# Channel sums of a LayerNorm-conv-FFN block: late groups summed one by one with four partial sums, group 1 summed on VectorE, weights loaded behind the pixels and cast on ScalarE

## The chip, the cores and the metric

One core of one Trainium2 chip runs the kernel. The metric is the device time of one execution in microseconds (us); the time given for a kernel is the median of several runs. The engines are TensorE (PE), VectorE (DVE), ScalarE (ACT), GpSimd (POOL) and SyncE (SP), each with its own instruction stream; they meet through semaphores. DMAs are issued by SP, ACT and POOL.

## What is computed

```python
x = x + conv(_ln_c(x))              # x: (8, 24, 64, 64) float32
t = to_tokens(x)                    # a token is one pixel with its 24 channels
t = t + ffn(_ln_t(t), W1, b1, W2, b2)
x = from_tokens(t)

def _ln_c(v, eps=1e-06):            # over the 24 channels of a pixel
    m = jnp.mean(v, axis=1, keepdims=True)
    s = jnp.var(v, axis=1, keepdims=True)
    return (v - m) / jnp.sqrt(s + eps)
def _qlinear(x, W, b):              # q_mul: 5 exponent and 2 mantissa bits, q_acc: 5 and 10
    y = q_acc(jnp.einsum('bsk,nk->bsn', q_mul(x), q_mul(W)))
    return q_acc(y + q_mul(b))
def ffn(x, W1, b1, W2, b2):         # 24 -> 96 -> 24 channels
    return _qlinear(jax.nn.relu(_qlinear(x, W1, b1)), W2, b2)
```

The "conv" multiplies each pixel by V/(V + 1e-6), where V counts visits that depend on a Sobel map of the channel mean. After a LayerNorm over the channels that mean is zero up to rounding, so V is a constant pattern (`share`) unless a test (`unevenness`, `flag`) finds the map uneven; the branch for that case is not taken here.

## The kernel before, in words

The pixels lie on 128 partitions and are cut into eight groups (`NG`) of 32 pixels per partition with 24 channels, 384 KB each. The groups form four units of 1, 1, 2 and 4 groups (`UNIT_SIZE`), which share the small statistics instructions.

For each group: the sum over the channels; `centre` (pixels less the mean); `square` on ScalarE; the sum of the squares on TensorE (`sum_squares`) and its end on VectorE (`take_var`); per unit, the standard deviations and gains (`first_std`, `inverse_std`, `conv_gain`, `second_std`, `second_inverse`, `second_norm`); `quantise` to 8-bit floats; then the network: `turn` (transpose on TensorE), `copy_turned` (ACT), three tiles of `first_layer` (PE), `round_hidden` (ACT), `bias_relu` and `quantise_hidden` (DVE), `second_layer` (PE), `round_ffn` (ACT), `second_bias` (DVE). The result of a group is the conv product (POOL or DVE), plus the pixels by an accumulating DMA from POOL, plus the output of the network, by DMA for groups 0 to 4 and on VectorE (`add_ffn`) for 5 to 7; SP stores it, and ACT the last half group.

The channel sums are made in three ways. Group 0 is reduced by VectorE straight from the pixels (`reduce_pixels`). Groups 1 to 3 are summed by TensorE with an identity as the weights: six f32 matmuls a group, each with four channels (128 columns), add up four partial sums in PSUM, and `take_sums` adds these four on VectorE. Groups 4 to 7 go through `sum_late_channels`: 24 matmuls, each with one channel of all four groups (also 128 columns), add up the whole sum, and VectorE only copies it. In the profile an f32 matmul is two records. `sum_late_channels` waits for all four groups to have landed.

Nothing schedules the kernel: each engine runs a list written out by hand (`first_groups` in each engine's block), which begins after `WARM` matmuls on zeros on TensorE; `keep_busy` puts three more such matmuls (`FILL`) into later places. The constants (identity, share, both weights, both biases) are one array `fixed`, loaded by two DMAs from ACT at the start while SP issues the eight groups of pixels. VectorE casts the identity to bf16 ahead of everything and the weights and biases behind the centring of group 1 (`cast_weights`).

## Time and profile before

| | |
|---|---|
| median of 3 runs | 68.5 us (67.98 to 68.86) |
| the profiled execution | 68.58 us |
| its span, first to last instruction | 66.7 us |
| busy in the span: TensorE, VectorE, ScalarE, GpSimd | 52.7, 55.5, 42.2, 22.4 us |
| moved by DMA | 12.07 MB |

The profile shows one execution. Times count from the first instruction of the span. L553, L565 and L583 are the matmuls of `sum_channels`, `sum_late_channels` and `sum_squares`; L782 is the copy of the late sums, L784 the reduce of partial sums, L793 `centre`, L800 `take_var`. Two neighbouring instructions of an engine overlap a little, so a start is worth more than an end.

### The profile page before, as it was taken

The page shows a single profiled execution, that of the slowest core. Times are in us where ns is not written, and L with a number is a line of the kernel's source. Part 1 is how long each engine was busy: PE and PEld are TensorE (multiplying, and loading weights), DVE is VectorE, ACT ScalarE, POOL GpSimd, SP SyncE. Part 2 cuts the span into 40 slices and gives each one's busy share as a digit, 9 for nine tenths or more (in the row PEclk, how much of TensorE's full clock was granted, in tenths as well). Part 3 has the DMA queues.
Part 4 walks back from the last instruction along what each step waited for, and adds up shares of the span by engine and source line. Part 5 has one row for each costly group of instructions (what it writes and reads, how often), then busy time and mean ns, then how long its engine had stood idle before and what let it go on. Part 6 is the DMA issues. An engine that isn't in the chain of part 4 may idle for free.

```text
span 66.7 us, 1369 instructions
## 1 busy us (share of the span) xinstructions
PE 52.7 (79%) x482; PEld 37.6 (56%) x486; DVE 55.5 (83%) x121; ACT 42.2 (63%) x60; POOL 22.4 (34%) x24
## 2 busy tenths in 40 slices
PE   2996999999999999997675969979998897570000
PEld 1343999999998999946121623826282734260000
DVE  2039598979799999899999999999999999999500
ACT  0800550751009999849999799999999997432000
POOL 2000000002879505600097989981534081000000
PEclk9999999999999999999999999999999999999855
DMA  0899998000009191997000896999997979997670
GB/s 0 234 380 407 418 418 345 0 10 0 0 9 197 30 203 33 173 178 135 0 0 0 160 203 138 206 328 216 208 317 181 254 278 302 208 290 260 243 260 16
DMA packets 4619, 12.07 MB, mean 181 GB/s; under 512 B 512, under 2 KB 896, under 8 KB 4608
## 3 DMA queue, kind: packets, MB, share of 16 engines
q0 software_dynamic: 1872, 5.11, 38.8%
q1 hardware_dynamic: 2304, 6.10, 24.1%
q10 hardware_dynamic: 432, 0.72, 3.0%
q8 instruction: 6, 0.10, 0.6%
q14 instruction: 5, 0.04, 0.2%
HBM read 3.67 MB, written 3.15 MB: 102 GB/s over the span
## 4 chain that ended last, share of the span: by engine, by line
ACT 28%; PE 24%; DVE 17%; issue 14%; DMA 7%; DVEq 2%; SPq 1%; ACTq 0%
ACT hidden_rounded L441 15%; PE ps_ffn L565 8%; DMA pixels<-in_x 7%; PE ps_ffn L553 6%; ACT packed_t L432 4%; ACT squares L410 4%; PE ps_hidden L583 4%; DVE hidden_act L862 4%; DVE hidden_q L871 3%; ACT ffn_rounded L451 3%; DVE ffn_out L879 3%; PE ps_ffn L583 2%; PE ps_ffn L638 2%; PE ps_hidden L616 2%; DVE packed L850 2%
## 5 line engine op out<-in xcount | busy, mean ns | idle before, releaser
L441 ACT ACTIVATE hidden_rounded<-ps_hidden 128x1024 f16<-128x1024 f32 x24 | 23.8, 1045 | 0.3 <-PE ps_hidden L616 0.3
L359 POOL TENSOR_TENSOR result<-centred,gain 128x768 f32<-128x768 f32 x5 | 9.1, 1826 | 21.4 <-DVE ps_values L841 15.4
L616 PE MATMUL ps_hidden<-packed_t,w1q 96*128 96x512 fp8e5 x48 | 13.9, 380 | 1.6 <-ACT packed_t L432 1.0
L862 DVE TENSOR_SCALAR hidden_act<-hidden_rounded,b1q 128x1024 f16<-128x1024 f16 x24 | 11.6, 482 | 0.2 <-ACT hidden_rounded L441 0.2
L410 ACT ACTIVATE squares<-centred 128x768 f32<-128x768 f32 (+1 forms) x9 | 6.6, 763 | 5.0 <-DVE centred L793 5.0
L638 PEld LDWEIGHTS ps_ffn<-w2q,hidden_q 128*128 128x128 fp8e5 x168 | 7.5, 98 | 3.9 <-DVE hidden_q L871 2.9
L347 POOL DMA_DIRECT2D result<-pixels x8 | 7.9, 982 | 4.8 <-DVE result L831 3.1
L638 PE MATMUL ps_ffn<-w2q,hidden_q 128*128 128x96 fp8e5 x168 | 8.3, 206 | 1.3 <-DVE hidden_q L871 1.1
L583 PE MATMUL ps_ffn<-squares,fixed 128*128 128x128 f32 x72 | 9.2, 277 | 0.0
L583 PEld LDWEIGHTS ps_ffn<-squares,fixed 128*128 128x128 f32 x72 | 8.7, 192 | 0.5
L871 DVE TENSOR_SCALAR hidden_q<-hidden_act 128x2048 uint16<-128x2048 uint16 (+1 forms) x16 | 8.9, 554 | 0.0
L432 ACT ACTIVATE packed_t<-ps_turned 96x512 bf16<-96x512 bf16 x8 | 5.0, 623 | 5.2 <-PE ps_turned L601 5.2
L353 POOL DMA_DIRECT2D result<-ffn_out x5 | 5.6, 1126 | 6.0 <-DVE ffn_out L879 6.0
L793 DVE SCALAR_TENSOR_TENSOR centred<-ps_values,pixels 128x768 f32<-128x768 f32 (+1 forms) x9 | 7.5, 863 | 0.1
L850 DVE TENSOR_TENSOR packed<-centred,ps_values 128x768 fp8e5<-128x768 f32 x8 | 7.3, 944 | 0.0
L616 PEld LDWEIGHTS ps_hidden<-packed_t,w1q 96*128 96x128 fp8e5 x48 | 3.6, 97 | 5.7 <-ACT packed_t L432 2.0
L451 ACT ACTIVATE ffn_rounded<-ps_ffn 128x768 f16<-128x768 f32 x7 | 5.8, 831 | 1.3 <-PE ps_ffn L638 1.3
L565 PE MATMUL ps_ffn<-pixels,fixed 128*128 128x128 f32 x48 | 5.5, 275 | 0.0
L565 PEld LDWEIGHTS ps_ffn<-pixels,fixed 128*128 128x128 f32 x48 | 5.4, 192 | 0.0
L741 PE MATMUL ps_ffn<-warm 128*128 128x512 bf16 x11 | 4.3, 568 | 1.2 <-DVE warm L1164 1.2
L651 PE MATMUL ps_ffn<-warm 128*128 128x512 bf16 x15 | 4.2, 380 | 0.9 <-ACT ffn_rounded L451 0.9
L553 PE MATMUL ps_ffn<-pixels,fixed 128*128 128x128 f32 x36 | 4.3, 277 | 0.6 <-DMA pixels<-in_x 0.6
(54 smaller groups left out, 54.2 us busy)
## 6 DMA issues: line engine op xcount, KB each, us to landing
pixels<-in_x SPq DMA_DIRECT2D x8, 384.0 KB, 6.4
result<-pixels POOLq DMA_DIRECT2D x8, 384.0 KB, 4.3
out<-result SPq DMA_DIRECT2D x7, 384.0 KB, 3.6
result<-ffn_out POOLq DMA_DIRECT2D x5, 384.0 KB, 4.7
fixed<-in_fixed ACTq DMA_DIRECT2D x1, 449.5 KB, 5.4
out<-result SPq DMA_DIRECT2D x1, 192.0 KB, 2.8
out<-result ACTq DMA_DIRECT2D x1, 192.0 KB, 3.7
fixed<-in_fixed ACTq DMA_DIRECT2D x1, 64.0 KB, 3.6
```

The costliest lines, as they stand in the source:

```text
L347: pool.dma_start(result[:, n], pixels[:, n], accum_op=ALU.add).then_inc(s.residual[n], 16)
L359: nc.gpsimd.tensor_tensor(result[:, n], centred[:, n], group_values(gain, n), ALU.mult).then_inc(s.conv_pool, 1)
L410: nc.scalar.activation(squares[:, n, lo * GPIX:hi * GPIX], centred[:, n, lo:hi, :].rearrange("p c s -> p (c s)"), ACT.Square).then_inc(squ ...
L441: nc.scalar.activation(hidden_rounded[:, i % HIDDEN_BUFS], ps_hidden[:, i % 2], ACT.Copy).then_inc(s.hidden_rounded, 1)
L553: last = nc.tensor.matmul(ps_channel[u][:, n - UNIT_START[u]], ident, pixels[:, n, c:c + CB, :], start=(c == 0), stop=(c == C - CB))
L565: last = nc.tensor.matmul(ps_late_channels, ident, pixels[:, 4:NG, c, :], start=(c == 0), stop=(c == C - 1))
L583: last = nc.tensor.matmul(ps_square[u][:, n - UNIT_START[u]], ident, squares[:, n, c * GPIX:(c + CB) * GPIX], start=(c == 0), stop=(c == C ...
L616: last = nc.tensor.matmul(ps_hidden[:, i % 2, b * BANK:(b + 1) * BANK], w1q[:, t * P:(t + 1) * P], packed_t[:, n % 2].bitcast(E5M2)[:, b:: ...
L638: last = nc.tensor.matmul(ffn_banks(n)[:, half, at * CQ:(at + 1) * CQ], hidden_q[:, n % 2, t, col * P:(col + 1) * P].bitcast(E5M2)[:, 0::2 ...
L850: nc.vector.tensor_tensor(packed[:, n % 2].rearrange("p j (c q) b -> p j c b q", q=Q), centred[:, n].rearrange("p c (j b q) -> p j c b q", ...
L862: nc.vector.tensor_scalar(hidden_act[:, n % 2, t], hidden_rounded[:, (n * TILES + t) % HIDDEN_BUFS], b1q[:, t:t + 1], 0.0, ALU.add, ALU.ma ...
L871: nc.vector.tensor_scalar(hidden_q[:, n % 2, lo:hi], hidden_act[:, n % 2, lo:hi].bitcast(U16), 1.0 / 256, None, ALU.mult).then_inc(s.hidde ...
```

## The change

It has these parts:

- Channel sums: group 1 is reduced by VectorE like group 0; groups 4 to 7 are summed by TensorE one by one with four partial sums each (`sum_channels`), each waiting for its own pixels only, and VectorE adds the four partial sums.
- Constants: the DMA of everything behind the share goes to SP, behind the pixels; the share has a DMA of its own on ACT, behind the load of the activation table. The identity, weights and biases are cast on ScalarE.
- `WARM` is 9 instead of 11.
- The hand-written orders change on all engines.

```diff
-SUM_SETS = [(0, 1), (1, 2), (2, 4), (4, 8)]
+SUM_SETS = [(2, 4), (4, 8)]
-WARM = 11
+WARM = 9
-        ps_channel = [None, partial_sums(ps_ffn[:, 0], 1), partial_sums(ps_ffn[:, 1], 2)]
-        ps_late_channels = ps_ffn[:, 0, 0:4 * GPIX]
+        ps_channel = [partial_sums(ps_ffn[:, 1], 2), partial_sums(ps_ffn[:, 0], 4)]
...
             for n in range(NG):
                 sp.dma_start(pixels[:, n], x[n]).then_inc(pixels_in[n], 16)
+            sp.dma_start(fixed[:, FIXED_AT["w1"]:], fixed_in[:, FIXED_AT["w1"]:]).then_inc(weights_in, 16)
...
-                pool.wait_ge(centred_vector, 6)
+                pool.wait_ge(sums_taken, 2)
                 conv(s, 1)
...
-                pool.wait_ge(s.hidden_q, 3)
+                pool.wait_ge(s.hidden_act, 6)
                 conv(s, 4)
...
+            def cast_weights():
+
+                act.wait_ge(weights_in, 16)
+                nc.scalar.activation(w1q[:], w1_in, ACT.Copy, saturate=False).then_inc(first_weights, 1)
+                nc.scalar.activation(b1e[:], b1_in, ACT.Copy, saturate=False).then_inc(biases_cast, 1)
+                nc.scalar.activation(b2e[:], b2_in, ACT.Copy, saturate=False).then_inc(biases_cast, 1)
+                nc.scalar.activation(w2q[:], w2_in, ACT.Copy, saturate=False).then_inc(second_weights, 1)
+                act.wait_ge(biases_cast, 2)
+                nc.scalar.activation(b1q[:], b1e[:], ACT.Copy).then_inc(first_bias, 1)
+                nc.scalar.activation(b2q[:], b2e[:], ACT.Copy).then_inc(second_bias_ready, 1)
...
             act.dma_start(fixed[:, 0:FIXED_AT["share"]], fixed_in[:, 0:FIXED_AT["share"]]).then_inc(ident_in, 16)
-            act.dma_start(fixed[:, FIXED_AT["share"]:], fixed_in[:, FIXED_AT["share"]:]).then_inc(weights_in, 16)
...
             nc.scalar.activation(table_warm[:], table_warm[:], ACT.Sqrt)
+            act.dma_start(fixed[:, FIXED_AT["share"]:FIXED_AT["w1"]],
+                          fixed_in[:, FIXED_AT["share"]:FIXED_AT["w1"]]).then_inc(share_in, 16)
+            act.wait_ge(ident_in, 16)
+            nc.scalar.activation(ident_bf[:], ident, ACT.Copy).then_inc(ident_cast, 1)
...
-            def sum_late_channels(part):
-
-                if part == 0:
-                    for n in range(4, NG):
-                        pe.wait_ge(pixels_in[n], 16)
-
-                    pe.wait_ge(sums_taken, 1)
-                for c in range(part * 6, (part + 1) * 6):
-                    last = nc.tensor.matmul(ps_late_channels, ident, pixels[:, 4:NG, c, :],
-                                            start=(c == 0), stop=(c == C - 1))
-                if part == 3:
-                    last.then_inc(sums_ready, 1)
-
...
-                dve.wait_ge(sums_ready, lo if hi == NG else hi - 1)
-                if hi == NG:
-                    nc.vector.tensor_copy(sums, ps_late_channels).then_inc(sums_taken, 1)
-                else:
-                    nc.vector.tensor_reduce(sums.rearrange("p (g s) -> p g s", s=GPIX),
-                                            ps_channel[i].rearrange("p g c s -> p g s c"),
-                                            AX_X, ALU.add).then_inc(sums_taken, 1)
+                dve.wait_ge(sums_ready, hi - SUM_SETS[0][0])
+                nc.vector.tensor_reduce(sums.rearrange("p (g s) -> p g s", s=GPIX),
+                                        ps_channel[i].rearrange("p g c s -> p g s c"),
+                                        AX_X, ALU.add).then_inc(sums_taken, 1)
...
             def first_groups(s):
                 reduce_pixels(0)
                 centre(0)
-                take_sums(1)
+                reduce_pixels(1)
                 centre(1)
-                cast_weights()
-                take_sums(2)
+                take_sums(0)
...
-            dve.wait_ge(ident_in, 16)
-            nc.vector.tensor_copy(ident_bf[:], ident).then_inc(ident_cast, 1)
```

The orders themselves are best read as lists. TensorE before, from its first instruction on (rows are matmuls; L553 sums channels of groups 1 to 3, L565 of groups 4 to 7, L583 sums squares, L601 turns a group, L616 is a tile of the first layer):

```order
L741 MATMUL ps_ffn<-warm 128x512 x11
L553 MATMUL ps_ffn<-pixels,fixed 128x128 x18
L583 MATMUL ps_hidden<-squares,fixed 128x128 x12
L565 MATMUL ps_ffn<-pixels,fixed 128x128 x24
L583 MATMUL ps_ffn<-squares,fixed 128x128 x6
L601 MATMUL ps_turned<-ident_bf,packed 96x128 x4
L583 MATMUL ps_ffn<-squares,fixed 128x128 x6
L616 MATMUL ps_hidden<-packed_t,w1q 128x512 x2
L601 MATMUL ps_turned<-ident_bf,packed 96x128 x4
L583 MATMUL ps_ffn<-squares,fixed 128x128 x6
```

TensorE after, the same place (L570 now sums the channels of groups 2, 3 and 4 to 7; L587, L605 and L620 are squares, turns and first layer):

```order
L744 MATMUL ps_ffn<-warm 128x512 x9
L570 MATMUL ps_ffn<-pixels,fixed 128x128 x12
L587 MATMUL ps_hidden<-squares,fixed 128x128 x12
L570 MATMUL ps_ffn<-pixels,fixed 128x128 x24
L605 MATMUL ps_turned<-ident_bf,packed 96x128 x4
L587 MATMUL ps_ffn<-squares,fixed 128x128 x6
L620 MATMUL ps_hidden<-packed_t,w1q 128x512 x2
L587 MATMUL ps_ffn<-squares,fixed 128x128 x6
L620 MATMUL ps_hidden<-packed_t,w1q 128x512 x2
L605 MATMUL ps_turned<-ident_bf,packed 96x128 x4
```

Two warm-up matmuls and the six of group 1 are gone; the first turn stands ahead of the squares of group 2, and a first layer ahead of the squares of group 3.

ScalarE after, from its first DMA on (L545 and L549 load identity and share, L552 casts the identity, L412 squares, L419 and L425 are the two square roots, L465 to L471 the six casts, L434 copies a turned group). Before, no cast stood here, two DMAs stood first, and the squares of groups 2 and 3 followed each other behind the first L419:

```order
L412 ACTIVATE squares<-centred 128x768
L419 ACTIVATE std<-square_sums,eps_c 128x32
L425 ACTIVATE std<-scaled_var,eps_t 128x32 x2
L465 ACTIVATE w1q<-fixed 96x384
L466 ACTIVATE b1e<-fixed 128x3
L467 ACTIVATE b2e<-fixed 128x96
L468 ACTIVATE w2q<-fixed 128x288
L470 ACTIVATE b1q<-b1e 128x3
L471 ACTIVATE b2q<-b2e 128x96
L412 ACTIVATE squares<-centred 128x768
L434 ACTIVATE packed_t<-ps_turned 96x512
```

The casts stand between the second square root of group 1 and the square of group 3, which is the last thing ahead of the first turned group.

VectorE after, from the late sums on (L774 adds partial sums, L783 centres, L790 takes a variance, L852 is `bias_relu`, L797 and L826 invert, L809 to L814 are `conv_gain`, L861 is `quantise_hidden`). Before, the first three rows were a COPY, the same three centrings and the same variance, and no L852 or L861 stood ahead of the gains:

```order
L774 TENSOR_REDUCE ps_values<-ps_ffn 128x128
L783 SCALAR_TENSOR_TENSOR centred<-ps_values,pixels 128x768 x3
L790 TENSOR_REDUCE square_sums<-ps_ffn 128x64
L852 TENSOR_SCALAR hidden_act<-hidden_rounded,b1q 128x1024
L783 SCALAR_TENSOR_TENSOR centred<-ps_values,pixels 128x768
L797 RECIPROCAL inv_std<-std 128x64
L852 TENSOR_SCALAR hidden_act<-hidden_rounded,b1q 128x1024
L809 TENSOR_TENSOR gain<-fixed,inv_std 128x64
L811 SCALAR_TENSOR_TENSOR scaled_once<-gain,square_sums 128x64
L814 SCALAR_TENSOR_TENSOR scaled_var<-gain,scaled_once 128x64
L861 TENSOR_SCALAR hidden_q<-hidden_act 128x2048
L826 RECIPROCAL inv_std<-std 128x64
```

Two bias steps and a hidden quantise have moved ahead of the second inverse. Further on, pairs of neighbours change places in the lists of PE, ACT and DVE (a `turn` or `copy_turned` earlier, `round_ffn` later, `unevenness` earlier).

## Rows read from the trace of the kernel before

**Rows 1.** The page: busy us and share of the span of each engine.
```profile
PE 52.7 (79%) x482; PEld 37.6 (56%) x486; DVE 55.5 (83%) x121; ACT 42.2 (63%) x60; POOL 22.4 (34%) x24
```
**Rows 2.** The chain that ended last: start us, us, what.
```profile
6.12 4.26 PE ps_ffn L553 x36
10.37 2.68 PE ps_hidden L583 x24
13.05 5.36 PE ps_ffn L565 x48
18.41 1.34 PE ps_ffn L583 x12
19.75 0.24 PE ps_turned L601 x4
```
**Rows 3.** Timeline of VectorE: start us, busy us, then the instruction and idle before.
```profile
4.56 1.46 DVE L773 TENSOR_REDUCE ps_values<-pixels 128x32 f32<-128x768 f32 x1
...
8.94 0.35 DVE L763 CAST w1q<-fixed 96x384 fp8e5<-96x384 f32 x1
...
9.93 0.21 DVE L768 CAST b2q<-b2e 128x96 f16<-128x96 fp8e5 x1
...
18.45 0.30 DVE L782 COPY ps_values<-ps_ffn 128x128 f32<-128x128 f32 x1 [0.53 <-PE ps_ffn L565]
18.78 2.69 DVE L793 SCALAR_TENSOR_TENSOR centred<-ps_values,pixels 128x768 f32<-128x768 f32 x3
21.41 0.42 DVE L800 TENSOR_REDUCE square_sums<-ps_ffn 128x64 f32<-128x256 f32 x1
...
27.32 0.49 DVE L862 TENSOR_SCALAR hidden_act<-hidden_rounded,b1q 128x1024 f16<-128x1024 f16 x1 [0.25 <-ACT hidden_rounded L441]
...
29.33 0.68 DVE L800 TENSOR_REDUCE square_sums<-ps_ffn 128x128 f32<-128x512 f32 x1
```
**Rows 4.** Stretches: length; PE, PEld, DVE, ACT, POOL busy; granted clock; DMA share, GB/s.
```profile
0.00:4.40 4.40, 3.17 (x8) 1.20 (x9) 0.37 (x3) 1.49 (x2) 0.34 (x6) 1.00 0.59 182
...
46.00:56.00 10.00, 8.93 (x96) 4.82 (x95) 9.90 (x23) 9.98 (x13) 3.91 (x4) 1.00 0.93 252
...
18.45:62.70 44.25, 36.08 (x363) 23.75 (x365) 43.22 (x87) 36.41 (x49) 20.22 (x17) 1.00 0.75 177
```
**Rows 5.** Loads of groups 0 and 1, then 2 and 3, with issue-to-landing times.
```profile
L327 SPq DMA_DIRECT2D pixels<-in_x x2: 383/404/426, 0.7 to 1.2; - x2
...
DMA to landing us min/median/max: 3.4/4.1/4.8
...
L327 SPq DMA_DIRECT2D pixels<-in_x x2: 424/428/432, 1.7 to 2.1; - x2
...
DMA to landing us min/median/max: 5.6/5.9/6.1
```
**Rows 6.** DMA issues: the constants behind the identity, KB, us to landing.
```profile
fixed<-in_fixed ACTq DMA_DIRECT2D x1, 449.5 KB, 5.4
```
**Rows 7.** Groups of instructions by form on ScalarE: busy us, mean ns, idle before.
```profile
L410 ACT ACTIVATE squares<-centred 128x768 f32<-128x768 f32 x7 | 5.6, 834 | 1.4 <-DVE centred L793 1.4
```
**Rows 8.** Timeline of TensorE, first layer and second turn: start us, us, instruction.
```profile
21.21 0.60 PE L616 MATMUL ps_hidden<-packed_t,w1q 96*128 96x512 fp8e5 x2
21.64 0.39 PE L601 MATMUL ps_turned<-ident_bf,packed 128*96 128x128 bf16 x4
```
**Rows 9.** Timeline of ScalarE around its long wait: start us, us, instruction, idle before.
```profile
15.25 0.32 ACT L423 ACTIVATE std<-scaled_var,eps_t 128x32 f32<-128x32 f32 x1 [0.96 <-DVE scaled_var L824]
20.01 0.59 ACT L432 ACTIVATE packed_t<-ps_turned 96x512 bf16<-96x512 bf16 x1 [4.45 <-PE ps_turned L601]
```
**Rows 10.** Warm-up matmuls: timeline row, then ns min/median/max, first and last start us.
```profile
1.23 4.26 PE L741 MATMUL ps_ffn<-warm 128*128 128x512 bf16 x11 [1.23 <-DVE warm L1164]
...
L741 PE MATMUL ps_ffn<-warm x3: 634/634/634, 3.3 to 4.2; 128*128 128x512 bf16 x3
...
L741 PE MATMUL ps_ffn<-warm x4: 379/409/634, 4.2 to 5.1; 128*128 128x512 bf16 x4
```

More of the change, by code:

```diff
@@ L476, in first_groups @@
                 square(2)
-                square(3)
                 first_std(1)
@@ L480, in first_groups @@
                 second_std(s, 1)
+                cast_weights()
+                square(3)
                 copy_turned(s, 0)
                 square(4)
+                round_hidden(s, 0, 0)
                 square(5)
                 first_std(2)
-                round_hidden(s, 0, 0)
+                round_hidden(s, 0, 1)
+                square(6)
+                square(7)
+                second_std(s, 2)
                 copy_turned(s, 1)
-                square(6)
-                second_std(s, 2)
-                round_hidden(s, 0, 1)
-                square(7)
                 round_hidden(s, 0, 2)
@@ L548, in sum_channels @@
             def sum_channels(n):
-                u = unit_of(n)
+                i = sum(n >= hi for lo, hi in SUM_SETS)
                 pe.wait_ge(pixels_in[n], 16)
                 for c in range(0, C, CB):
-                    last = nc.tensor.matmul(ps_channel[u][:, n - UNIT_START[u]], ident, pixels[:, n, c:c + CB, :],
+                    last = nc.tensor.matmul(ps_channel[i][:, n - SUM_SETS[i][0]], ident, pixels[:, n, c:c + CB, :],
                                             start=(c == 0), stop=(c == C - CB))
                 last.then_inc(sums_ready, 1)
-            def sum_late_channels(part):
-                if part == 0:
-                    for n in range(4, NG):
-                        pe.wait_ge(pixels_in[n], 16)
-                    pe.wait_ge(sums_taken, 1)
-                for c in range(part * 6, (part + 1) * 6):
-                    last = nc.tensor.matmul(ps_late_channels, ident, pixels[:, 4:NG, c, :],
-                                            start=(c == 0), stop=(c == C - 1))
-                if part == 3:
-                    last.then_inc(sums_ready, 1)
             def sum_squares(n):
@@ L720, in first_groups @@
                 first_layer(s, 5, 2)
+                turn(s, 7)
                 first_layer(s, 6, 0)
                 keep_busy(s, 4)
-                turn(s, 7)
                 second_layer(s, 4)
@@ L1087, in first_groups @@
                 take_var(2)
+                bias_relu(s, 0, 0)
                 centre(7)
                 inverse_std(2)
+                bias_relu(s, 0, 1)
                 conv_gain(s, 2)
-                bias_relu(s, 0, 0)
+                quantise_hidden(s, 0, 0, 2)
+                second_inverse(s, 2)
                 conv(s, 2)
-                second_inverse(s, 2)
-                conv(s, 3)
-                bias_relu(s, 0, 1)
-                second_norm(s, 2)
-                bias_relu(s, 0, 2)
-                quantise(s, 2)
-                quantise_hidden(s, 0, 0, 2)
-                take_var(3)
-                quantise_hidden(s, 0, 2, 3)
-                bias_relu(s, 1, 0)
+                bias_relu(s, 0, 2)
+                second_norm(s, 2)
+                quantise_hidden(s, 0, 2, 3)
+                quantise(s, 2)
+                bias_relu(s, 1, 0)
+                take_var(3)
+                conv(s, 3)
                 inverse_std(3)
```

61 lines of the change are left out of this document (27 added, 34 removed).

## Prediction, made before the changed kernel ran

> **What bounds the kernel now.** I read four views, from coarse to fine. The page first [rows 1]: VectorE is busy 83% of the span, TensorE 79%, ScalarE 63%. Two engines so close can't both be the bound all the way; one may hand over to the other, and I look for the place. The chain of waits shows it [rows 2]: after pixel group 1 has landed, the chain is TensorE alone and without a pause, 36 records of channel sums (4.26 us), 24 of squares (2.68), 48 of late channel sums (5.36), and then squares of group 2. The late sums end at 18.41 us. VectorE's timeline has the other side [rows 3]: it sits idle 0.53 us until they are ready, copies them out at 18.45, centres group 4 at 18.78, and from there it hardly stops. The table by stretches confirms it [rows 4]: from 18.45 to 62.70, 43.22 us of 44.25 are busy. The missing 1.03 us are spread; the one wait of some size is 0.25 us at 27.32 for ScalarE [rows 3].
>
> So what starts the first late centring (18.78) sets the end, as long as the work behind it stays the same and finds its partners on time. ScalarE is full in the later part too (9.98 of 10.00 us between 46 and 56) [rows 4]: it must not start later either.
>
> **What the change takes off TensorE.** One record is one of the two passes of an f32 matmul, 12 per group. Group 1 is no longer summed there: 12 records, 4.26/36 x 12 = 1.42 us by mean; without the end of the last record, by the steps of the squares (2.68/24 x 12), 1.34. I take 1.36, so 4.26 becomes 2.90 for groups 2 and 3. The late sums are cut otherwise, six matmuls a group with four channels each in place of 24 over all four groups, but that is 24 matmuls of 128 columns both times: 48 records, 5.36 us, no saving. They no longer need all four groups before the first one, but they start behind the squares, when these groups have landed anyway (steps of 0.97 us from group 3 at 8.2 put group 7 at 12.1, and the late sums began at 13.05) [rows 2, 5].
>
> **When TensorE can start.** Its first real work is now group 2, not 1. Before, group 1 landed 4.8 us after its issue at 1.18 (5.98), group 2 5.6 after 1.65 (7.25), group 3 6.1 after 2.1 (8.2) [rows 5]. The 449.5 KB of constants behind the identity were on the way at the same time, issued at 1.2 and landed 5.4 us later, at 6.6 [rows 6]. 385.5 KB of them now go behind the pixels on SyncE's queue, about the 384 KB of one group, and 64 KB stay ahead (the share). So once the constants had landed group n+1 should land when group n did: group 3 at 7.25 and, one step of 0.97 us less (from 7.25 to 8.2), group 2 at 6.25. With the 0.14 us from landing to first matmul (5.98 to 6.12) TensorE starts at about 6.35. The bounds: 6.12, when TensorE had group 1 behind nearly the same bytes (one group and the identity with the constants), and 6.45.
>
> TensorE then goes 6.35 + 2.90 + 2.68 + 5.36 = 17.29, against 18.41: **1.12 us earlier**. This holds if it finds the squares of group 1. VectorE now sums groups 0 and 1 itself (1.46 us each) [rows 3]. Group 0 landed at 0.74 + 3.4 = 4.14 [rows 5]; its sum began only at 4.56, behind the cast of the identity, which leaves VectorE. I take 4.25. A centring is 2.69/3 = 0.90 us [rows 3], and 1.0 for group 0, which has it in two halves. So the centring of group 0 ends at 4.25 + 1.46 + 1.0 = 6.71, the sum of group 1 at 8.17, its centring at 9.1, and its square on ScalarE (0.83) [rows 7] at 10.0. TensorE wants it at 6.35 + 2.90 + 1.34 = 10.59. That is 0.6 us of slack, so the 1.46 us added to VectorE lie beside TensorE's work. The six weight casts, from the first at 8.94 to the end of the last at 9.93 + 0.21 = 10.14, leave VectorE [rows 3]: 1.2 us that pay for most of it. VectorE then takes the sums of groups 2 and 3 when TensorE has them, at 6.35 + 2.90 = 9.25, against 10.37 at the end of those sums before [rows 2]. So its own chain moves up by the same 1.1 us and ends ahead of the late sums as it did, by the idle 0.53 us.
>
> **What the change adds on the way.** The late sums now come as four partial sums: a reduce of 128x512 to 128x128 instead of a copy. The same shape stands in the trace at 29.33: 0.68 us, against 0.30 for the copy [rows 3]. **0.38 us given back.** Centring of group 4 begins at 17.29 + 0.04 + 0.33 (18.45 to 18.78) + 0.38 = 18.04, 0.74 earlier.
>
> Next is the variance of groups 2 and 3. TensorE now does: turn group 0 (0.24) [rows 2], squares 2 (1.34), one first layer (21.21 to 21.64, 0.43) [rows 8], squares 3 (1.34), so 17.29 + 0.24 + 1.34 + 0.43 + 1.34 = 20.64, and 20.68 on VectorE. Before, no first layer stood ahead. VectorE gets there after 18.04 + 2.63 (18.78 to 21.41) = 20.67. So the added wait is nil, but by a hair, and this step is the one to look at: any time that TensorE loses here is lost. It starts at 20.68 instead of 21.41, 0.73 earlier.
>
> ScalarE takes the casts. It had nothing from 15.57 to 20.01 but the wait for the turned group [rows 9]. Its rows bound a cast: 0.32 us for 128x32 [rows 9] and 0.83 for 128x768 [rows 7]. The widest cast has 384 columns, half way, 0.56, and four of the six are small: 2 x 0.56 + 4 x 0.32 = 2.4 us, between 1.9 and (all at 0.56) 3.4. From 14.5 (15.57 less 1.1) 2.4 us give 16.9, and square 3 (0.83) 17.7. The turned group 0 comes at 17.53, so its copy (0.59) ends at 18.3; the first layer needs it at 17.29 + 0.24 + 1.34 = 18.87. At 3.4 us it would end at 19.3 and cost 0.4. I take nothing, and 0.4 as the other end. The weights land 0.97 us behind the last group of pixels, at 12.2, before anyone asks. The cast of the identity lies beside the warm-up matmuls.
>
> From 20.68 on all engines hold the same instructions as before in other places. The first bias step now stands ahead of the centring of group 7, the first hidden quantise ahead of the second inverse. What they wait for comes from ScalarE, and its own start (the turned group 0) moves from 20.01 to about 17.7, 2.3 us, further than VectorE's 0.73; so the hidden tiles are there. The 0.25 us wait at 27.32 [rows 3] should go. I cannot find another. GpSimd's multiply of group 4 waits for the sixth bias step instead of the third hidden quantise, which comes behind it in the new order too; it starts earlier, and so do the DMA additions and stores queued behind it on POOL and SP.
>
> Sum: 1.12 - 0.38 + 0.25 = **1.0 us less**. The profiled execution took 68.58 us with a span of 66.7, and the median of the three runs is 68.5. So 67.6 by the execution, and I say **67.5** for the median.
>
> **The rivals.** *A clock that has not risen.* The burst of warm-up matmuls shrinks from 11 to 9, and the pause behind it grows: 1.23 + 4.26 = 5.49 to 6.12 was 0.63 us [rows 2, 10], now it is from two matmuls earlier (4.7 to 5.1) to 6.35, some 1.3 to 1.6 us. The granted clock reads 1.00 for the first 4.4 us [rows 4], but the matmuls tell more [rows 10]: the ones that start at 3.3 to 4.2 us take 634 ns, and of the last four, from 4.2 to 5.1, the fastest takes 379. That is the step from 1.2 to 2.4 GHz, and it fell about where the new burst ends. If it came later, the sums of groups 2 and 3 would run at the lower level, 24 records x 0.11 (5.36/48) = 2.7 us more on a chain without slack: 67.6 + 2.7 = **70.3 us**. It decides as slower if nearly all 24 are caught (over 2.3 us). For it: the tie. Against it: before, the pause of 0.63 us changed nothing, and nine matmuls still cover the moment of the rise seen here.
> The Trainium skill (TensorE: Matmul & The Clock Gate, Why this matters for your kernels) advises to keep TensorE busy in one go before the work that counts, since the lower level is the default; by that rule two warm-up matmuls less are a risk, and the sum would be 70.3 instead of 67.6. The trace agrees that the lower level comes first (634 ns ahead of 379).
>
> *The new order costs what the start gives.* From 28 us on VectorE and ScalarE are both full, and every moved pair (bias steps, hidden quantise, turned groups) may meet a tile that isn't there. A miss the size of those in the profile (0.25 to 0.5 us), twice: **68.3 us**. Against it: ScalarE's lead is the larger one.
>
> *More than the sum.* Group 2 lands at the early bound (0.23), and the new order also takes up half of the 1.03 us that VectorE stands still (0.3 beyond what I count): 67.5 - 0.5 = **67.0 us**.
>
> **How the numbers follow.** The sum as worked out 0.58 (its own range 67.1 to 68.1), more than the sum 0.20, given back in the order 0.14, the clock 0.08. 67.13 and 69.87 are the marks of 2%, about what a measurement of this kernel can tell from no change. Faster by over 2%: the third case and the edge of the first, 0.23; slower: most of the clock's, 0.07; the rest, 0.70, within. The range leaves out the clock and the far end of the third case: 66.8 to 68.4.
>
> **What would show it.** Right: TensorE's first f32 sum at about 6.35 us, the last late sum at 17.3, VectorE's 128x512 reduce at 17.3 with 0.68 us, the first late centring at 18.0, the variance of groups 2 and 3 at 20.7, VectorE done 1.0 us earlier than 62.7. Wrong: f32 sums that step by 0.22 us (clock); squares of group 1 that TensorE waits for (VectorE's second sum was not hidden); idle times of VectorE behind 20.7 with ScalarE or TensorE as their end (the order).

## The result, and the profile after the change

| | before | after |
|---|---|---|
| median | 68.53 us (67.98 to 68.86) | 71.21 us (70.42 to 72.23, 10 runs) |
| profiled execution, span | 68.58, 66.7 us | 70.61, 68.6 us |

The ratio is 1.037 (95% interval 1.032 to 1.042): slower by 2.7 us, where 1.0 us less was forecast. Executions that took over 1.5% longer than the fastest of their kernel are left out of the ratios, here and below, and stay in the medians and ranges.

The page first: which engines are busy, for how long and with how many instructions.

```profile
PE 52.7 (77%) x468; PEld 37.5 (55%) x472; DVE 55.6 (81%) x114; ACT 44.1 (64%) x67; POOL 22.1 (32%) x24
```

No engine does clearly more than before, except ScalarE, 1.9 us [rows 1]. TensorE has 14 records less and still 52.7 us: its records have become longer, or they wait. So the time is in waits and in the clock, and the chain says where (start us, us, what):

```profile
1.65 5.73 DMA pixels<-in_x
7.52 4.34 PE ps_ffn L570 x24
11.86 2.68 PE ps_hidden L587 x24
14.54 5.37 PE ps_ffn L570 x48
19.94 0.71 DVE ps_values L774
20.67 2.69 DVE centred L783 x3
```

(The row `PE ps_hidden L587` is the squares of groups 0 and 1, the second `PE ps_ffn L570` the late sums.) Against [rows 2]: TensorE starts at 7.52, not at the forecast 6.35, because group 2 lands at 1.65 + 5.73 = 7.38, not 6.25. And 24 records take 4.34 us where 36 took 4.26. The squares (2.68) and late sums (5.37) are what they were. The late sums end at 19.91, 1.50 us later than before; the forecast had them 1.12 earlier.

How the loads of groups 1 and 2 landed, from the trace (duration and time of issue, then issue to landing); before, group 1 took 4.8 and group 2 5.6 [rows 5]:

```profile
L328 SPq DMA_DIRECT2D pixels<-in_x x2: 425/426/427, 1.2 to 1.7; - x2
...
DMA to landing us min/median/max: 4.8/5.3/5.7
```

Group 2 landed no earlier than before (5.7 for 5.6), although 385.5 KB had left its way. What each engine had between the instructions, TensorE:

```profile
1.23 4.02 PE L744 MATMUL ps_ffn<-warm 128*128 128x512 bf16 x9 [1.23 <-DVE warm L1153]
7.52 4.34 PE L570 MATMUL ps_ffn<-pixels,fixed 128*128 128x128 f32 x24 [2.27 <-DMA pixels<-in_x]
```

The burst ends at 5.25 and then TensorE stands still for 2.27 us; before it was 0.63. By forms (ns min/median/max, start of the first and of the last) the clock shows, in the burst, then in the first and the second half of the 24 sums:

```profile
L744 PE MATMUL ps_ffn<-warm x9: 606/631/631, 1.2 to 4.6; 128*128 128x512 bf16 x9
...
L570 PE MATMUL ps_ffn<-pixels,fixed x12: 421/421/551, 7.5 to 10.0; 128*128 128x128 f32 x12
...
L570 PE MATMUL ps_ffn<-pixels,fixed x12: 275/275/421, 10.2 to 11.6; 128*128 128x128 f32 x12
```

No matmul of the burst runs at the higher level, 2.4 GHz, where the last three of before had begun to (438, 380 and 379 ns, beside 634; [rows 10] has them with the one ahead of them), and the sums start at the lower level and change over about halfway, at 10.2 us.

VectorE from the late sums on, and at the end:

```profile
19.94 0.70 DVE L774 TENSOR_REDUCE ps_values<-ps_ffn 128x128 f32<-128x512 f32 x1 [0.80 <-PE ps_ffn L570]
20.67 2.69 DVE L783 SCALAR_TENSOR_TENSOR centred<-ps_values,pixels 128x768 f32<-128x768 f32 x3
23.32 0.42 DVE L790 TENSOR_REDUCE square_sums<-ps_ffn 128x64 f32<-128x256 f32 x1
...
63.08 1.03 DVE L880 TENSOR_TENSOR result<-result,ffn_out 128x384 f32<-128x384 f32 x2
```

Before, the last of these rows was

```profile
61.59 1.03 DVE L890 TENSOR_TENSOR result<-result,ffn_out 128x384 f32<-128x384 f32 x2
```

Centring starts at 20.67 (before 18.78, +1.89), the variance at 23.32 (21.41, +1.91), and the last addition at 63.08 (+1.49). Behind the centring the new order is no loss, it gives 0.4 us back: the wait of 0.25 us at 27.32 [rows 3] is gone, and no other shows. But the span grew by 1.9, not by 1.5. The rest is in the last store:

```profile
out<-result ACTq DMA_DIRECT2D x1, 192.0 KB, 4.1
```

In rows of this kind the last number is the time from issue to landing, us. Before:

```profile
out<-result ACTq DMA_DIRECT2D x1, 192.0 KB, 3.7
```

### The profile page after: what moved, and what is told of

Its sections match the earlier page's. It is cut to its first block, busy times and chain, and to the rows that moved or that the text cites. A ratio compares the mean times of both kernels' runs of the same rounds, so it can differ in the third digit from the quotient of the medians.

```text
span 68.6 us, 1340 instructions
## 1 busy us (share of the span) xinstructions
PE 52.7 (77%) x468; PEld 37.5 (55%) x472; DVE 55.6 (81%) x114; ACT 44.1 (64%) x67; POOL 22.1 (32%) x24
## 3 DMA queue, kind: packets, MB, share of 16 engines
q1 hardware_dynamic: 2448, 6.49, 25.5%
## 4 chain that ended last, share of the span: by engine, by line
DVE 28%; PE 25%; ACT 14%; issue 13%; DMA 8%; DVEq 2%; SPq 1%; ACTq 0%
PE ps_ffn L570 14%; ACT hidden_rounded L443 10%; DMA pixels<-in_x 8%; PE ps_ffn L642 5%; DVE centred L783 5%; DVE hidden_q L861 5%; DVE hidden_act L852 4%; PE ps_hidden L587 4%; DVE packed L840 4%; DVE ffn_out L869 3%; ACT ffn_rounded L453 2%; DVE result L880 1%; ACT packed_t L434 1%; PE ps_hidden L620 1%; DVEq L278 1%
## 5 line engine op out<-in xcount | busy, mean ns | idle before, releaser
L620 PE MATMUL ps_hidden<-packed_t,w1q 96*128 96x512 fp8e5 x48 | 14.2, 380 | 1.8 <-ACT packed_t L434 0.8
L852 DVE TENSOR_SCALAR hidden_act<-hidden_rounded,b1q 128x1024 f16<-128x1024 f16 x24 | 11.6, 482 | 0.1
L570 PE MATMUL ps_ffn<-pixels,fixed 128*128 128x128 f32 x72 | 9.9, 304 | 2.3 <-DMA pixels<-in_x 2.3
L570 PEld LDWEIGHTS ps_ffn<-pixels,fixed 128*128 128x128 f32 x72 | 9.6, 219 | 3.2 <-issue 3.2
L412 ACT ACTIVATE squares<-centred 128x768 f32<-128x768 f32 (+1 forms) x9 | 6.7, 765 | 4.5 <-DVE centred L783 4.5
L587 PE MATMUL ps_ffn<-squares,fixed 128*128 128x128 f32 x72 | 9.0, 277 | 0.0
L861 DVE TENSOR_SCALAR hidden_q<-hidden_act 128x2048 uint16<-128x2048 uint16 (+1 forms) x16 | 8.9, 557 | 0.0
L587 PEld LDWEIGHTS ps_ffn<-squares,fixed 128*128 128x128 f32 x72 | 8.7, 192 | 0.5
L783 DVE SCALAR_TENSOR_TENSOR centred<-ps_values,pixels 128x768 f32<-128x768 f32 (+1 forms) x9 | 7.5, 863 | 0.1
L355 POOL DMA_DIRECT2D result<-ffn_out x5 | 4.8, 969 | 6.5 <-DVE ffn_out L869 6.4
L620 PEld LDWEIGHTS ps_hidden<-packed_t,w1q 96*128 96x128 fp8e5 x48 | 3.5, 98 | 5.9 <-ACT hidden_rounded L443 3.2
L434 ACT ACTIVATE packed_t<-ps_turned 96x512 bf16<-96x512 bf16 x8 | 4.7, 593 | 2.3 <-PE ps_turned L605 2.3
L766 DVE TENSOR_REDUCE ps_values<-pixels 128x32 f32<-128x768 f32 x2 | 2.9, 1461 | 3.0 <-DMA pixels<-in_x 3.0
## 6 DMA issues: line engine op xcount, KB each, us to landing
fixed<-in_fixed SPq DMA_DIRECT2D x1, 385.5 KB, 8.3
```

The source lines that it names most:

```text
L570: last = nc.tensor.matmul(ps_channel[i][:, n - SUM_SETS[i][0]], ident, pixels[:, n, c:c + CB, :], start=(c == 0), stop=(c == C - CB))
L587: last = nc.tensor.matmul(ps_square[u][:, n - UNIT_START[u]], ident, squares[:, n, c * GPIX:(c + CB) * GPIX], start=(c == 0), stop=(c == C ...
L620: last = nc.tensor.matmul(ps_hidden[:, i % 2, b * BANK:(b + 1) * BANK], w1q[:, t * P:(t + 1) * P], packed_t[:, n % 2].bitcast(E5M2)[:, b:: ...
L783: nc.vector.scalar_tensor_tensor(centred[:, n, lo:hi, :], group_values(channel_sums, n)[:, lo:hi, :], -1.0 / C, pixels[:, n, lo:hi, :], AL ...
L852: nc.vector.tensor_scalar(hidden_act[:, n % 2, t], hidden_rounded[:, (n * TILES + t) % HIDDEN_BUFS], b1q[:, t:t + 1], 0.0, ALU.add, ALU.ma ...
L861: nc.vector.tensor_scalar(hidden_q[:, n % 2, lo:hi], hidden_act[:, n % 2, lo:hi].bitcast(U16), 1.0 / 256, None, ALU.mult).then_inc(s.hidde ...
```

## The experiments

A name that starts with a is the changed kernel with an edit, one that starts with b the kernel before with an edit. They ran in three groups, each group on one chip of its own and beside the kernel before: a_warm16, b_warm9, a_share_late and a_g1pe (kernel before: 68.29 us), a_warm13, a_share_warm14, a_g1pe_share and a_best (68.36), a_warm13_split, a_split, b_g1dve and a_best10 (68.42). Ratios are to that neighbour.

### The clock, and first one part each

**a_warm16**: the changed kernel with a longer burst.

```diff
-WARM = 9
+WARM = 16
```

> The changed kernel with 16 warm-up matmuls instead of 9; nothing else. Theory C (clock): the changed kernel loses because TensorE pauses from 5.25 to 7.52 us behind a shorter burst, and its first 24 records of sums then run partly at the lower level (4.34 us instead of 2.90). With 16 the pause shrinks to about 1 us or to nothing, the 24 records take 2.8 to 2.9 us again, and the median falls by 1.4 to 2 us, from 71.2 to about 69.5. Rival L (late start and added work: the load gives group 2 no earlier than before, the reduce of four partial sums costs 0.4, the new order the rest): the sums may take 2.9 us, but the time stays above 70.5, since what counts lies behind.

Measured: 69.95 us (69.89 to 70.16, 4 runs), ratio 1.025 (1.018 to 1.033). Beside its own neighbour the loss is 1.7 us instead of 2.7, so 1.0 us came back, less than the 1.4 to 2 that were expected. The chain:

```profile
7.47 2.92 PE ps_ffn L570 x24
10.39 2.68 PE ps_hidden L587 x24
13.07 5.37 PE ps_ffn L570 x48
18.47 0.71 DVE ps_values L774
```

The 24 sums take 2.92 instead of 4.34: the clock cost 1.42 us in the profiled execution of the changed kernel. The late sums end at 18.44, as before the change (18.41), and the last addition starts at 61.61 (before 61.59). Yet it is still 1.7 us slower than before. Up to VectorE's last instruction nothing is lost; the store behind it is:

```profile
out<-result ACTq DMA_DIRECT2D x1, 192.0 KB, 4.9
```

That is 1.2 us more than before, the whole growth of the span (67.9 for 66.7). I had not expected this; it is taken up below.

**b_warm9**: the kernel before, with 9 warm-up matmuls instead of 11.

> The kernel before with 9 warm-up matmuls instead of 11; nothing else. Theory C: the burst ends two matmuls earlier, the pause before the first sum grows from 0.6 to about 1 us or the burst misses the rise in some executions; the 36 records of first sums then take over 5 us and the median rises by 1 to 2.5 us. Rival L: the clock rises as before, nothing changes: 68.5 us within 0.4.

Measured: 68.31 us (67.57 to 70.61, 11 runs), ratio 0.994 (0.988 to 1.000). The profiled execution is one of the long ones, and its chain shows the clock late here too:

```profile
6.62 5.79 PE ps_ffn L553 x36
```

(4.26 before.) Group 1 also landed 0.5 us later in this execution than before (6.49 for 5.98), so that the pause was 1.38 us. The median didn't rise, as the rival had it; but two of the eleven executions took over 70 us, and the one of them that was profiled lost 1.53 us to the clock, as the theory had it. With a short pause nine are enough most of the time, not always.

**a_share_late**: the changed kernel, the share loaded with the weights by one DMA behind the pixels.

```diff
-            sp.dma_start(fixed[:, FIXED_AT["w1"]:], fixed_in[:, FIXED_AT["w1"]:]).then_inc(weights_in, 16)
+            sp.dma_start(fixed[:, FIXED_AT["share"]:], fixed_in[:, FIXED_AT["share"]:]).then_inc(weights_in, 16)
...
-            act.dma_start(fixed[:, FIXED_AT["share"]:FIXED_AT["w1"]],
-                          fixed_in[:, FIXED_AT["share"]:FIXED_AT["w1"]]).then_inc(share_in, 16)
...
-                    dve.wait_ge(share_in, 16)
+                    dve.wait_ge(weights_in, 16)
```

> The changed kernel with the share loaded behind the pixels too, in one DMA with the weights, so that only the identity (64 KB) competes with the pixels. In the changed kernel group 1 landed at 5.98 and group 2 at 7.38 us, not earlier than before, and between 4 and 6.5 us the loads moved only 225 to 363 GB/s against 360 to 418. Theory S: the share's DMA of 512-byte rows slows the engines; without it group 1 lands at about 5.2 and group 2 at 6.3, TensorE starts at 6.4 and the time falls by about 1 us or more (the pause shrinks too). Rival R: the start of one queue is slow by itself, whatever goes beside it; group 2 still lands at 7.2 or later and the time stays within 0.4 us of 71.2.

Measured: 68.52 us (67.29 to 72.77, 10 runs), ratio 0.999 (0.994 to 1.004). The chain:

```profile
1.65 4.69 DMA pixels<-in_x
6.48 2.92 PE ps_ffn L568 x24
9.39 2.68 PE ps_hidden L585 x24
12.07 5.37 PE ps_ffn L568 x48
17.47 0.71 DVE ps_values L772
18.20 2.69 DVE centred L781 x3
```

```profile
60.61 1.03 DVE L878 TENSOR_TENSOR result<-result,ffn_out 128x384 f32<-128x384 f32 x2
```

This is the path of the prediction: group 2 at 6.34 (forecast 6.25), TensorE at 6.48 (6.35), centring at 18.20 (18.04), and the last addition 0.98 us earlier than before, where 1.0 was forecast. The DMA of 64 KB, 512 bytes per partition, had cost group 2 7.38 - 6.34 = 1.04 us. The other profiles agree: in the five with this DMA beside the pixels and group 1 on VectorE, group 2 lands at 7.33 to 7.43, in the two without it (this one and a_share_warm14) at 6.34 and 6.48. By volume alone, at the 411 GB/s that loads ran at before, it would be 0.16. The Trainium skill (DMA: Bandwidth & Descriptors, Bandwidth) has a table of loads issued by GpSimd in which 64 KB take 0.95 us. That is near the 1.04, but it is the time of such a load by itself; here ACT issued it and what is measured is the delay of another.

The traces' single packets show what fits better than bytes. Behind the identity, the constants on the way with the pixels were 128 packets of 3596 bytes before, and group 2 landed at 7.25 (7.59 in b_g1dve); after the change they are 128 packets of 512 bytes, and it landed at 7.38; in this run there are none, and it landed at 6.34. So in these loads the delay goes with the number of packets, not with their size. Over 16 engines 128 packets are 8 each, 1.04/8 = 0.13 us per packet as an estimate, where a pixel packet of 3072 bytes takes 0.12. Whether fewer, longer rows on the same queue, or the short rows on SyncE's queue, would cure it was not tried.

The range of this kernel is wide: four of ten executions took 69.31 to 72.77 us. The likely cause is the clock, with nine warm-up matmuls and a pause of 1.73 us; a_share_warm14 below, with 14, has none above 69.39.

**a_g1pe**: the changed kernel, group 1 summed on TensorE again.

```diff
-SUM_SETS = [(2, 4), (4, 8)]
+SUM_SETS = [(1, 2), (2, 4), (4, 8)]
...
             def first_groups(s):
+                sum_channels(1)
                 sum_channels(2)
...
-                reduce_pixels(1)
-                centre(1)
                 take_sums(0)
+                centre(1)
+                take_sums(1)
...
```

> The changed kernel with group 1 summed on TensorE again (12 more records, 9 warm-up matmuls kept). Theory C: TensorE's real work starts at 6.12 us as before, behind a pause of 0.9 us instead of 2.3, so more executions find the clock up; the 12 records more are what the earlier start buys, and the time is 69 to 70 us, below the changed kernel. Rival L: the late sums end no earlier than in the changed kernel (19.9 us) and the time stays at 71.

Measured: 68.08 us (67.76 to 70.03, 10 runs), ratio 0.996 (0.992 to 1.000). Beside its neighbour that is 0.2 us less, after 2.7 more: this one step takes back 2.9 us, more than the 1 to 2 that were expected. The chain and, below it, the last store:

```profile
6.08 4.25 PE ps_ffn L570 x36
10.34 2.68 PE ps_hidden L587 x24
13.02 5.37 PE ps_ffn L570 x48
18.41 0.71 DVE ps_values L776
19.15 2.69 DVE centred L785 x3
...
out<-result ACTq DMA_DIRECT2D x1, 192.0 KB, 2.9
```

TensorE works on group 1 while group 2 is on its way, the pause is short (0.85 us) and the clock holds in this execution; two of the ten took 69.83 and 70.03 us. The last store, at 2.9 us, is also 1.2 us shorter than in the changed kernel. Centring starts 0.37 us later than before (19.15 for 18.78, the reduce), but the last addition starts at 61.56, 0.03 earlier: the orders behind pay for the reduce.

**b_g1dve**: the opposite, the kernel before with only group 1 moved to VectorE.

```diff
-SUM_SETS = [(0, 1), (1, 2), (2, 4), (4, 8)]
+SUM_SETS = [(2, 4), (4, 8)]
...
             def first_groups(s):
-                sum_channels(1)
                 sum_channels(2)
...
-                take_sums(1)
+                reduce_pixels(1)
                 centre(1)
...
```

> The kernel before with one part of the change: group 1 summed by VectorE, not by TensorE; everything else (11 warm-up matmuls, load order, casts, orders, late sums by copy) as before. TensorE can't start before group 2, which landed at 7.25 us: it starts at 7.4 instead of 6.12 and does 1.36 us less, so the late sums end at 18.4 as before and nothing is gained (theory L, start and work cancel). With theory F on top, the last store takes 4 to 5 us instead of 3.7, and with the pause of 1.9 us behind the warm-up some executions find the lower clock: 69 to 70 us. If moving group 1 is worth its 1.36 us, as the prediction had it: 67.2.

Measured: 68.85 us (67.80 to 69.93, 4 runs) beside 68.42; too scattered for a ratio. The chain decides:

```profile
7.72 2.92 PE ps_ffn L552 x24
10.64 2.68 PE ps_hidden L581 x24
13.32 5.36 PE ps_ffn L563 x48
...
q8 instruction: 5, 0.08, 0.5%
...
out<-result ACTq DMA_DIRECT2D x1, 192.0 KB, 2.9
```

TensorE starts 1.60 us later (7.72 for 6.12) and has 1.34 less to do (4.26 - 2.92). The move by itself is worth nothing in this profile: TensorE waits for group 2 instead of working on group 1, and the late sums end at 18.68 (18.41 before). It can pay only when group 2 comes earlier, as in a_share_late. The clock held behind a burst of eleven and a pause of 1.74 us. The expected last store of 4 to 5 us did not come: it took 2.9. The last two rows are taken up in the next part.

### The tail

In a_warm16 the page's queue of instruction code had also changed (packets, MB, share of the 16 engines' span):

```profile
q8 instruction: 6, 0.10, 0.8%
```

It was 0.6% before and in the changed kernel, with the same six packets of 16 KB. In the raw packets of a_warm16 two of them start at 62.04 and 62.35 us and take 1.3 and 2.2 us, so the second runs until 64.56, into the store of the last half of the result (issued at 62.66). In a_g1pe there is one at 59.18 and one at 61.74 that ends at 62.67, when the store is issued, and the store takes 2.9 us. In all these runs one more packet starts after 64 us. My theory: code is fetched as an engine goes through it, so the number of TensorE's instructions sets when the fetch comes, and where it meets the last store, one of its 16 DMA engines comes late. The rival: the slower store belongs to the changed orders or to the time of the issue.

**a_warm13**: the changed kernel with WARM 13.

> The changed kernel with 13 warm-up matmuls (16 gave 69.95 us, 9 gives 71.2). With 16, VectorE's whole timeline was that of the kernel before (last addition at 61.61 against 61.59 us), and yet the span was 67.9 instead of 66.7: the last store took 4.9 us from issue to landing instead of 3.7. Theory F (instruction fetches: 16 KB packets of 0.9 to 2.2 us on one of the 16 DMA engines, which fall into the last store at a place that depends on how many instructions TensorE has behind it): with 13 the compute timeline is again within 0.2 us of 16's, but the last store's time to landing is another one, 2.9 to 4.5 us. Rival G (summing group 1 on VectorE, or the load order, makes the end longer in some fixed way): the last store takes 4.9 us again and the time is 69.9 to 70.2. For the clock: 13 cover the pause nearly as well as 16, so no execution over 71.

Measured: 69.67 us (68.88 to 70.44, 10 runs), ratio 1.012 (1.007 to 1.017).

```profile
7.47 2.92 PE ps_ffn L570 x24
...
out<-result ACTq DMA_DIRECT2D x1, 192.0 KB, 4.9
```

VectorE's last addition starts at 61.61. The store takes 4.9 us again: that is what the rival had said, and the theory had said 2.9 to 4.5, so this run speaks for the rival. The packets show why it didn't separate the two: three matmuls less moved nothing, the fetches start at 62.04 and 62.22 and the second ends at 64.51. A larger step was needed.

**a_warm13_split**: the same, but the last four warm-up matmuls of 512 columns are cut into sixteen of 128. The columns are the same; TensorE has 12 matmuls and 12 weight loads more.

```diff
-            for i in range(WARM):
+            for i in range(WARM - 4):
                 nc.tensor.matmul(ps_ffn[:, i % 2], warm[:, 0:P], warm[:], start=True, stop=True)
+            for i in range(16):
+                nc.tensor.matmul(ps_ffn[:, i % 2, 0:P], warm[:, 0:P], warm[:, 0:P], start=True, stop=True)
```

> The changed kernel with 13 warm-up matmuls' worth of columns, but the last four of 512 columns cut into sixteen of 128: 12 matmuls and 12 weight loads more on TensorE, about what group 1 had taken off its list, with the same columns. 13 whole ones gave 69.67 us; the last store took 4.9 us to land, with two 16 KB instruction fetches of 1.4 and 2.3 us beginning at 62.0 and 62.2, while it waited. Theory F (the number of TensorE's instructions decides when its last fetch comes): the compute timeline stays within 0.2 us, the fetches move apart (one near 59), the last store lands in 2.9 to 3.7 us and the time falls by 1 to 2 us, to about 68.2. Rival G (something else in the changed kernel makes the last store late): 4.9 us again, 69.7.

Measured: 68.10 us (67.58 to 68.35, 10 runs), ratio 0.996 (0.993 to 1.000). The medians of this kernel and a_warm13 are 1.57 us apart with the same columns of work; by the two ratios (0.996 and 1.012) it is about 1.1. Its chain, its queue of code and its last store:

```profile
7.57 2.92 PE ps_ffn L570 x24
10.48 2.68 PE ps_hidden L587 x24
13.16 5.37 PE ps_ffn L570 x48
18.56 0.71 DVE ps_values L776
...
q8 instruction: 6, 0.10, 0.6%
...
out<-result ACTq DMA_DIRECT2D x1, 192.0 KB, 3.1
```

All of VectorE's rows stand 0.1 us later than in a_warm13, and the span is 1.6 us shorter: 4.9 - 3.1 = 1.8 of it in the last store. The orders are the same in both and the issue only 0.1 us apart, so the rival falls. The fetches that stood at 62.04 and 62.22 now stand at 59.21 and 62.06, and the second takes 0.9 us instead of 2.3.

The raw packets of the other runs fit: where a fetch runs on for 1.3 to 1.9 us behind the issue of the last store, it takes 4.1 us (after), 4.7 (a_share_warm14) and 4.9 (a_warm16, a_warm13); where it ends before or at most 0.5 us behind the issue, 2.9 to 3.4 (the kernel before apart). Two things stay open. The store of the kernel before took 3.7 us although its fetch had ended at 62.62 and the store was issued at 62.65. And the number of instructions alone doesn't give the moment: b_g1dve has 12 records less than the kernel before and was expected late, but one packet is missing from its queue of code (five, not six) and the store took 2.9. No view says which of the 16 engines carries a packet, so that part of the theory is inferred.

**a_split**: the same cut with WARM 9.

> The changed kernel itself (9 warm-up matmuls' worth of columns) with the last four cut into sixteen of 128 columns. Theory F: the last store lands in about 3 instead of 4.1 us and the time is 0.5 to 1.3 us below 71.2; the late clock stays as it is. Rival G: 71.2 within 0.4.

Measured: 69.71 us (69.62 to 71.0, 5 runs), ratio 1.019 (1.012 to 1.027), 1.5 less than the changed kernel. Its profiled execution was the longest of the five, with the clock late for all 24 sums:

```profile
7.52 5.46 PE ps_ffn L570 x24
```

With the squares behind them (2.90 for 2.68) that is 2.8 us of clock. The last store took 3.1 us.

The four kernels with 9 or 13 warm-up matmuls, whole or cut, make a table. Each number is the median less that of the kernel before on the same chip, us:

| warm-up matmuls | whole | last four cut |
|---|---|---|
| 9 | +2.7 (after) | +1.3 (a_split) |
| 13 | +1.3 (a_warm13) | -0.3 (a_warm13_split) |

Either step takes off 1.4 to 1.6 us whether the other is made or not. The longer burst (clock) and the other number of instructions (tail) together remove the whole loss.

### Together

**a_share_warm14**: the share late and WARM 14.

> The changed kernel with the share behind the pixels and 14 warm-up matmuls: both things that the prediction took for granted are given. With the share behind the pixels and 9 warm-up matmuls, TensorE started at 6.48 us and the profiled execution took 67.29, but others up to 72.8. If those were the clock, 14 matmuls remove them: all executions within 67.0 to 68.3, median 67.4, so the prediction's 67.5. If the spread came from the load or the end, it stays (over 2 us between lowest and highest).

Measured: 68.34 us (67.70 to 69.39, 10 runs), ratio 0.995 (0.991 to 0.999). VectorE's last addition starts at 60.74, 0.85 us earlier than before, and the tail eats most of it: last store 4.7 us, code queue at 0.8% again. Expected were a median of 67.4 and nothing above 68.3; the executions near 70 and above are gone, but the tail was not in that expectation.

**a_g1pe_share**: group 1 on TensorE, the share late, WARM 11.

> The changed kernel with group 1 summed on TensorE, the share behind the pixels, 11 warm-up matmuls. Group 1 lands at 5.1 us; TensorE starts at 5.3 to 5.5, with no pause behind the warm-up, and ends the late sums at 5.4 + 4.25 + 2.68 + 5.37 = 17.7, against 18.41 before and 17.45 with group 1 on VectorE. If moving group 1 to VectorE was worth nothing but a pause, this is as fast as the kernel with the share behind the pixels and 14 warm-up matmuls within 0.4 us, about 67.5, and steadier. If it was worth its 1.36 us, this is over 1 us slower, 68.7.

Measured: 67.77 us (67.55 to 68.08, 4 runs), ratio 0.989 (0.982 to 0.996). Centring at 18.61, last addition at 61.02, last store 3.1 us. Its last addition comes 0.28 us after that of a_share_warm14, and its median is 0.57 below, since the store is 1.6 us shorter. So the time doesn't tell what the move of group 1 is worth; by the last addition it is 0.3 us, not 1.36.

**a_best**: the same with the late sums as before, 24 matmuls over four groups and a copy.

```diff
-                sum_channels(4)
-                sum_channels(5)
-                sum_channels(6)
-                sum_channels(7)
+                sum_late_channels()
...
```

> As the kernel with group 1 on TensorE, the share behind the pixels and 11 warm-up matmuls, but with the late sums as they were before (24 matmuls over all four groups, copied by VectorE instead of reduced). All groups have landed at 11.5 us and the late sums start at 12.3, so waiting for all four costs nothing, and the copy is 0.4 us shorter than the reduce on the path: 0.4 us less than the kernel before it, 67.1. If the four sums one by one were worth something, it is not faster.

Measured: 67.51 us (67.23 to 68.31, 4 runs), ratio 0.989 (0.980 to 0.997); expected 67.1. On VectorE:

```profile
17.90 0.30 DVE L782 COPY ps_values<-ps_ffn 128x128 f32<-128x128 f32 x1 [0.80 <-PE ps_ffn L579]
18.24 2.69 DVE L793 SCALAR_TENSOR_TENSOR centred<-ps_values,pixels 128x768 f32<-128x768 f32 x3
```

The copy takes back the 0.4 us at the centring (18.24 for 18.61), but the last addition comes only 0.08 us earlier (60.94): by then TensorE's squares end a wait of 0.37 us that a_g1pe_share doesn't have. **a_best10**, with WARM 10, starts the sums at 5.32 and centres at 17.93:

> The kernel with group 1 on TensorE, late sums copied, share and weights behind the pixels, casts on ScalarE and the new orders (67.5 us with 11 warm-up matmuls), with 10 warm-up matmuls. The burst with 11 ended at 5.78 us while group 1 had landed at 5.1 to 5.3; with 10 TensorE starts 0.2 to 0.3 us earlier if the clock is up by then: 67.3. If the shorter burst misses the rise in some executions, as the kernel before with 9 did, single executions lie over 69 and the median does not fall.

Measured: 67.74 us (67.16 to 68.19, 6 runs), ratio 0.990 (0.984 to 0.996), no better (expected 67.3); 0.3 us of the start are left at the last addition (60.64), and the two medians can't be told apart. Both are 1% faster than the kernel before.

## Why the prediction was wrong, point by point

The forecast was 67.5 us, the median 71.21. In the profiled executions the span grew by 1.9 us, where 1.0 less was forecast. Step by step:

- **"64 KB stay ahead (the share) ... group 2 at 6.25".** This step failed. I counted bytes, and took a small load beside the pixels as small in time. Group 2 landed at 7.38, 1.13 us behind the forecast; without that load it landed at 6.34 (a_share_late). With it the gain of 1.12 was gone: the saved 1.34 and the later start cancel, as in a_warm16, where the late sums end at 18.44 (18.41 before). This step took away the gain; it makes no loss by itself.
- **The clock.** This term was put at nothing in the sum, and it was the first part of the loss. The mechanism was in the text as a rival, at 8%, priced 2.7 us. It took 1.4 in the profiled execution and 2.8 in a_split's, so the price was right where nearly all sums are caught. The chance was wrong because it was weighed with a pause of 1.3 to 1.6 us; the failed load made it 2.27. The two risks weren't independent. Read from the matmuls, "nine matmuls still cover the moment of the rise" was false too: none of the nine ran at the higher level. The Trainium skill (TensorE: Matmul & The Clock Gate, Why this matters for your kernels) advises to keep TensorE busy without long gaps; the traces agree in direction, with 4.34 us for the 24 sums behind nine matmuls and 2.27 us of pause and 2.92 behind thirteen and 0.51. By that page's own figures this burst and this pause would have done; the measurement says otherwise, and it decides.
- **"4.26 becomes 2.90"**: right at the higher level, 2.92. The trace shows two records for each f32 matmul, and the sum needs no more than that count; that they are its "two passes" no run shows.
- **"0.38 us given back"** by the reduce: right (0.73 from the reduce's start to the centring, 0.33 before).
- **The new order, "+0.25":** right, and a little more came: 0.40 us between centring and end; a_g1pe shows the same 0.4. The wait of 0.25 us is part of it; the other 0.15 has no wait of its own in the profile.
- **VectorE's second sum, ScalarE's casts:** hidden, as said. The casts took 1.4 us, not 2.4; squares of group 1 were there in time. The weights landed at 13.2 us, not 12.2, still ahead of the first cast at 16.69.
- **The tail** was no step at all: I took what follows VectorE's last instruction as fixed, and it was the second part of the loss. The last store grew by 0.4 us in the profiled execution (4.1 for 3.7), and by 1.2 where the clock was mended (a_warm16, a_warm13).

So: 1.50 (late sums: 1.42 of clock and 0.08 where the saved work should have been a gain of 1.12) + 0.39 (reduce) - 0.40 (order) + 0.4 (tail) = 1.9 us, the growth of the span. From there to the difference of the medians, 2.7, 0.8 us are left, and no profile shows them. The timed executions have spans around 69.3 where the profiled one has 68.6. The tail is the likelier candidate: cutting four matmuls took 1.4 us off the difference of the medians, where the profiled stores differ by 1.0 (4.1 and 3.1). The clock is the other: the mean clock of the timed executions is lower.

## What to carry to other kernels

Work taken off the engine on the path is only worth what the next input allows: look first when the operand of the new first instruction lands, and let the engine work on what has landed (group 1) if it would wait otherwise. Put small constants into the large load behind the urgent ones, and size the warm-up burst to end when the data come, not for the start it had before (13 matmuls and a pause of 0.51 us held here, 9 and 2.27 did not). When a kernel's compute ends at the same time and the total differs, read the issue-to-landing time of the last store and the queue of instruction code.

## What the runs showed of the hardware that was not expected

- Instruction code is fetched by DMA: six packets of 16 KB in most runs here, and some of 8 KB in a second queue. Their moments move with the number of instructions. Twelve tiny matmuls more at the start took 1.1 us (by the ratios) to 1.57 us (by the medians, 69.67 to 68.10) off the kernel, while the last store went from 4.9 to 3.1 us and the fetch that had run into it ended at its issue.
- 64 KB with 512 bytes per partition, loaded beside pixels, moved group 2 by 1.04 us, six times its share of bytes. 128 packets of 512 bytes delayed it as much as 128 packets of 3596 bytes had (7.38 and 7.25 us).
- The same change-over of the clock falls differently from one execution to the next: behind a burst of nine, 24 records took 2.92 us with a pause of 1.73 (a_share_late) and 4.34 with one of 2.27 (after); behind nine matmuls' worth of columns, the last four cut, and again 2.27, they took 5.46 (a_split).
